# A hybrid state-space, attention and expert kernel: C reaches VectorE by DMA instead of through TensorE

### What is the reference?

```python
delta = softplus(xp[..., :1] * dt_w[:, 0] + dt_b)
Bm, Cm = xp[..., 1:1 + d_state], xp[..., 1 + d_state:]
dA = exp(delta[..., None] * A)
dBx = delta[..., None] * Bm[:, :, None, :] * xs[..., None]
h = dA_t * h + dBx_t                      # at each of 1024 tokens
y_t = einsum('bdn,bn->bd', h, C_t)
...
x = x + attn_a(layernorm(x)); x = x + ffn(layernorm(x))
x = x + attn_b(layernorm(x)); x = x + ffn(layernorm(x))
# ffn: h = gelu(tokens @ w1[e]); out = h @ w2[e]; weighted sum of the top 2 of 8 experts
```

### What does the change do?

C is no longer spread by TensorE. ScalarE copies the raw B and C rows of the next batch row once more, into the first 32 partitions of `piX`; one DMA puts the C rows into DRAM, and for each state one DMA reads a row of 4 KB 128 times into the one SBUF tile `ctile`, as soon as the C multiply of the state before is done. VectorE's C multiply is one instruction instead of two. B has two banks, and a state's two spreads are issued after the fourth or the eighth unit of the slot, one state ahead. The bank that this frees goes to the experts (four instead of three), `hid` holds three experts' halves instead of four, and the fourth expert's first matmuls now follow the first expert's second ones. SyncE's other transfers are placed among the C loads.

```diff
-        hid = sb("hid", [P, GE, FC, BANK])
+        hid = sb("hid", [P, GE - 1, FC, BANK])
+        ctile = sb("ctile", [P, T])
         piX = sb("piX", [P, T])
+        bc_raw = piX[0:NBC, :]
...
-        bc_bank = [ps(f"bc_bank{i}", [P, BANK]) for i in range(3)]
-        ffn_bank = [ps(f"ffn_bank{i}", [P, BANK]) for i in range(3)]
+        bc_bank = [ps(f"bc_bank{i}", [P, BANK]) for i in range(2)]
+        ffn_bank = [ps(f"ffn_bank{i}", [P, BANK]) for i in range(4)]
...
+        IN_USE, OUT_USE, GROUP_USES = (0, 2, 4, 7), (6, 9, 10, 11), 12
...
 # SyncE
+            def store_c(b):
+                sp.wait_ge(c_raw, (b + 1) * TH)
+                if b >= 2:
+                    sp.wait_ge(c_in, 16 * NS * (b - 1))
+                sp.dma_start(c_rows[b % 2], bc_raw[NS:NBC, :]).then_inc(c_stored, 16)
+            def load_c(b, n):
+                if n == 0:
+                    sp.wait_ge(c_stored, 16 * (b + 1))
+                sp.wait_ge(c_done, NS * b + n)
+                sp.dma_start(ctile[:, :], c_rows[b % 2][n:n + 1, :].to_broadcast([P, T])).then_inc(c_in, 16)
...
             for i in range(NB + 3):
-                if has(i, 3):
-                    store(i)
-                if has(i, 0) and has(i, 1):
-                    load_residual(i)
-                if has(i, -2):
-                    load(i + 2, i)
+                for s, slot in enumerate(SLOTS):
+                    if slot == "A1" and has(i, 3):
+                        store(i)
+                    if slot == "A1" and has(i, -1):
+                        store_c(i + 1)
+                    if slot == "A2" and has(i, 0) and has(i, 1):
+                        load_residual(i)
+                    if slot == "A3" and has(i, -2):
+                        load(i + 2, i)
+                    if has(i, 0):
+                        load_c(i, 2 * s)
+                        load_c(i, 2 * s + 1)
 # GpSimd, sum_states
-                pool.wait_ge(bc_free, 1 + BC_USES * b + 2 * TH * (n + 1))
+                pool.wait_ge(c_done, NS * b + n + 1)
 # ScalarE, prep_high
+                nc.scalar.activation(bc_raw[:, th * BANK:(th + 1) * BANK], prep_bank[0:NBC, :], ACT.Copy).then_inc(c_raw, 1)
 # VectorE
             def times_c(b, q, n):
+                j = NS * b + n
                 h = hs[n % 2]
-                dve.wait_ge(scanned, NS * b + n + 1)
-                for th in range(TH):
-                    cols = slice(th * BANK, (th + 1) * BANK)
-                    u = 2 * TH * n + TH + th
-                    dve.wait_ge(bc_full, BC_USES * b + u + 1)
-                    nc.vector.tensor_tensor(h[:, :, cols], h[:, :, cols],
-                                            bc_bank[u % 3][:, :].unsqueeze(1).to_broadcast([P, DH, BANK]),
-                                            ALU.mult).then_inc(bc_free, 1)
+                dve.wait_ge(scanned, j + 1)
+                dve.wait_ge(c_in, 16 * (j + 1))
+                nc.vector.tensor_tensor(h[:, :, :], h[:, :, :], ctile[:, :].unsqueeze(1).to_broadcast([P, DH, T]),
+                                        ALU.mult).then_inc(c_done, 1)
 # TensorE
+            def spread(j):
+                b, n = j // NS, j % NS
...
+                r = slice(2 * NBC * (b % 2), 2 * NBC * (b % 2 + 1))
+                for th in range(TH):
+                    u = TH * j + th
+                    pe.wait_ge(bc_free, max(u, 1))
+                    nc.tensor.matmul(bc_bank[u % 2][:, :], sel[r, n:n + 1].to_broadcast([2 * NBC, P]),
+                                     bcs[r, th * BANK:(th + 1) * BANK], start=True, stop=True).then_inc(bc_full, 1)
...
                     for unit in range(8):
-                        ahead = 8 * s + unit + AHEAD
-                        uses = range(AHEAD + 1) if ahead == AHEAD else range(ahead, min(ahead + 1, BC_USES))
-                        if has(i, 0):
-                            for use in uses:
-                                spread(i, q, use // (2 * TH), use % (2 * TH))
-                        if experts and unit < 4:
-                            expert_in(i, f, g, 2 * unit)
-                            expert_in(i, f, g, 2 * unit + 1)
-                        if experts and unit >= 4:
-                            expert_out(i, f, g, unit - 4)
+                        if experts and unit in (0, 1, 2, 4):
+                            expert_in(i, f, g, (0, 1, 2, None, 3)[unit])
+                        if experts and unit in (3, 5, 6, 7):
+                            expert_out(i, f, g, (3, 5, 6, 7).index(unit))
                         chains(q, i, slot, mslot, unit)
+                        if unit == 3 and has(i, 0):
+                            spread(NS * i + 2 * s + 1)
+                        if unit == 7 and NS * i + 2 * s + 2 < NS * NB:
+                            spread(NS * i + 2 * s + 2)
```

More of the change, by code:

```diff
@@ L56, in hybrid_kernel @@
     GROUPS = NE // GE * TH
+    c_rows = [nc.dram_tensor(f"c_rows{i}", (NS, T), F32, kind="Internal").ap() for i in range(2)]
     assert C == P and DH == 2 and FC == 2 and TH == 2 and NE == 8 and NBC == 32
@@ L203, in hybrid_kernel @@
         hc_added = sem("hc_added")
+        c_raw = sem("c_raw")
+        c_stored = sem("c_stored")
+        c_in = sem("c_in")
+        c_done = sem("c_done")
         x_scaled = sem("x_scaled")
@@ L216, in hybrid_kernel @@
         gap_exp = sem("gap_exp")
-        ffn_full = [sem(f"ffn_full{i}") for i in range(3)]
-        ffn_free = [sem(f"ffn_free{i}") for i in range(3)]
+        ffn_full = [sem(f"ffn_full{i}") for i in range(4)]
+        ffn_free = [sem(f"ffn_free{i}") for i in range(4)]
         headw_ready = sem("headw_ready")
@@ L229, in hybrid_kernel @@
         N_LOADS = 16
-        BC_USES = 2 * TH * NS
+        IN_USE, OUT_USE, GROUP_USES = (0, 2, 4, 7), (6, 9, 10, 11), 12
         P_CONV = TH
@@ L264, in group_use, with bank_full, bank_kept @@
             return rows(i, 1) * GROUPS + rows(i, 3) * GROUPS + (g + (GROUPS if f == 0 and has(i, 3) else 0))
+        def bank_full(i, f, g, u):
+            return group_use(i, f, g) * (GROUP_USES // 4) + u // 4 + 1
+        def bank_kept(i, f, g, u):
+            return bank_full(i, f, g, u) + 1
         def adds_done(i, f, g, v):
@@ L332, in load @@
                 sp.wait_ge(xn_ready, b)
+                sp.wait_ge(c_stored, 16 * b)
                 if has(i, 2):
@@ L348, in store @@
                 sp.dma_start(out[i - 3].rearrange("(b p) c -> p b c", p=P), xres[(i - 3) % 3][:, :, :]).then_inc(stored, 16)
+            def store_c(b):
[8 more added lines that the diff above has]
+                sp.dma_start(ctile[:, :], c_rows[b % 2][n:n + 1, :].to_broadcast([P, T])).then_inc(c_in, 16)
+            store_c(0)
             load(1, 0)
             for i in range(NB + 3):
-                if has(i, 3):
-                    store(i)
-                if has(i, 0) and has(i, 1):
-                    load_residual(i)
-                if has(i, -2):
-                    load(i + 2, i)
+                for s, slot in enumerate(SLOTS):
[10 more added lines that the diff above has]
+                        load_c(i, 2 * s + 1)
             sp.wait_ge(stored, 16 * NB)
@@ L426, in add_expert @@
                 G = group_use(i, f, g)
-                u = GE * FC + v
+                u = OUT_USE[v]
                 th = v % TH
                 xb = xres[(i - (3 if f else 1)) % 3]
-                pool.wait_ge(ffn_free[u % 3], G * 4 + (u // 3 + 2))
+                pool.wait_ge(ffn_free[u % 4], bank_kept(i, f, g, u))
                 if G > 0 or v >= TH:
@@ L490, in prep_high @@
                 act.wait_ge(prep_full, PREP_USES * b + P_BC + th + 1)
+                if th == 0 and b > 0:
+                    act.wait_ge(xn_ready, b + 1)
+                nc.scalar.activation(bc_raw[:, th * BANK:(th + 1) * BANK], prep_bank[0:NBC, :], ACT.Copy).then_inc(c_raw, 1)
                 nc.scalar.activation(bcs[2 * NBC * q:2 * NBC * q + NBC, th * BANK:(th + 1) * BANK], prep_bank[0:NBC, :],
@@ L559, in weigh_expert, with gelu @@
                     act.wait_ge(xr_added[th], adds_done(i, f, g, v) - 16 * (GE // TH))
-                act.wait_ge(ffn_full[u % 3], G * 4 + (u // 3 + 1))
+                act.wait_ge(ffn_full[u % 4], bank_full(i, f, g, u))
                 for tb in range(QB):
-                    last = nc.scalar.activation(wout_tmp[v][:, tb, :], ffn_bank[u % 3][:, tb * C:(tb + 1) * C], ACT.Copy,
+                    last = nc.scalar.activation(wout_tmp[v][:, tb, :], ffn_bank[u % 4][:, tb * C:(tb + 1) * C], ACT.Copy,
                                                 scale=wt[f][:, th * QB + tb, e:e + 1])
[L564 to L570, removed]
+                last.then_inc(ffn_free[u % 4], 1)
+            def gelu(i, f, g, v, fc):
+                u = IN_USE[v] + fc
+                if v == GE - 1 and fc == 0:
+                    act.wait_ge(ffn_full[OUT_USE[0] % 4], bank_full(i, f, g, OUT_USE[0]))
+                act.wait_ge(ffn_full[u % 4], bank_full(i, f, g, u))
```

(66 more changed lines are left out.)

### Where does the old version spend its time?

One profiled execution on the slowest core, in us unless ns is written; L12 is line 12 of the kernel. 1 busy time (PEld: TensorE's weight loads), 2 busy tenths in 40 slices (PEclk: granted clock), 3 DMA queues, 4 the chain that ended last, 5 costly groups with the idle time before them and its releaser, 6 DMA issues. The chain is left out here.

```text
span 2060.3 us, 21024 instructions
## 1 busy us (share of the span) xinstructions
PE 1689.5 (82%) x7218; PEld 1003.8 (49%) x7218; DVE 1606.8 (78%) x2247; ACT 1297.3 (63%) x2317; POOL 511.6 (25%) x445
## 2 busy tenths in 40 slices
PE   5464368866888999789987999799978998999987
PEld 2121133543454655554554655454555555676665
DVE  2799999889898988897889988997888999323220
ACT  1544425753657767576857677575857676676766
POOL 0001310350125213331225113331225222222212
PEclk9575568976889999999989999899989999999999
DMA  3155445664555757466656666465646776443334
GB/s 84 36 117 102 92 94 106 123 132 97 103 97 100 141 113 138 92 120 120 123 98 115 131 121 130 92 123 112 123 88 127 143 153 123 82 77 57 62 67 78
DMA packets 83674, 218.03 MB, mean 106 GB/s; under 512 B 7229, under 2 KB 33904, under 8 KB 67184
## 3 DMA queue, kind: packets, MB, share of 16 engines
q0 software_dynamic: 55296, 201.35, 51.8%
q1 hardware_dynamic: 28272, 15.34, 2.6%
HBM read 11.14 MB, written 4.19 MB: 7 GB/s over the span
## 5 line engine op out<-in xcount | busy, mean ns | idle before, releaser
L817 DVE TENSOR_TENSOR_SCAN hs<-dA,hs 128x1024 f32<-128x1024 f32 x256 | 607.6, 2415 | 3.1
L1141 PE MATMUL ffn_bank<-fnT,w1s 128*128 128x512 f32 x1024 | 546.9, 660 | 49.4 <-ACT hid L569 34.2
L1153 PE MATMUL ffn_bank<-w2s,hid 128*128 128x128 f32 x4096 | 525.5, 285 | 0.0
L1153 PEld LDWEIGHTS ffn_bank<-w2s,hid 128*128 128x128 f32 x4096 | 489.0, 196 | 54.5 <-issue 54.5
L1105 PE MATMUL bc_bank<-bcs,sel 64*128 64x512 f32 x512 | 279.7, 554 | 235.3 <-DVE hs L828 201.5
L569 ACT ACTIVATE hid<-ffn_bank 128x512 f32<-128x512 f32 x512 | 296.0, 597 | 187.3 <-PE ffn_bank L1141 185.8
L433 POOL DMA_DIRECT2D xres<-wout_tmp x256 | 243.1, 994 | 681.1 <-ACT wout_tmp L562 634.0
L562 ACT ACTIVATE wout_tmp<-ffn_bank,wt 128x128 f32<-128x128 f32 x1024 | 290.8, 380 | 141.7 <-PE ffn_bank L1153 138.2
L807 DVE TENSOR_TENSOR hs<-du,bc_bank 128x1024 f32<-128x1024 f32 x256 | 303.2, 1216 | 78.6 <-PE bc_bank L1105 77.7
L1105 PEld LDWEIGHTS bc_bank<-bcs,sel 64*128 64x128 f32 x512 | 104.0, 206 | 486.4 <-DVE hs L828 224.3
L406 POOL DMA_DIRECT2D ypost<-hs x128 | 117.2, 916 | 820.2 <-DVE hs L828 812.6
(11 more groups left out here) (146 smaller groups left out, 1236.0 us busy)
## 6 DMA issues: line engine op xcount, KB each, us to landing
ypost<-hs POOLq DMA_DIRECT2D x128, 1024.0 KB, 7.1
xres<-wout_tmp POOLq DMA_DIRECT2D x256, 256.0 KB, 5.2
piX<-in_x SPq DMA_DIRECT2D x8, 512.0 KB, 6.5
xres<-in_x SPq DMA_DIRECT2D x8, 512.0 KB, 7.5
out<-xres SPq DMA_DIRECT2D x8, 512.0 KB, 3.2
w1s<-in_w SPq DMA_DIRECT2D x1, 1024.0 KB, 6.7
dA<-in_in_w SPq DMA_DIRECT2D x1, 256.0 KB
dA<-in_out_w SPq DMA_DIRECT2D x1, 128.0 KB
```

Of the source, the lines that this page charges most:

```text
L817: last = nc.vector.tensor_tensor_scan(h[:, dh, :], dA[(n + q) % 3][:, dh, :], h[:, dh, :], 0.0, ALU.mult, ALU.add)
L1141: nc.tensor.matmul(ffn_bank[u % 3][:, :], w1s[:, e, fc * P:(fc + 1) * P], fnT[f][:, th * BANK:(th + 1) * BANK], start=True, stop=True).the ...
L1153: last = nc.tensor.matmul(ffn_bank[u % 3][:, tb * C:(tb + 1) * C], hid[:, v, fc, tb * P:(tb + 1) * P], w2s[:, e, fc, :], start=(fc == 0), ...
```

### How fast was the old version?

| | us |
|---|---|
| time, median of 3 runs | 2058.95 (2058.64 to 2062.77) |
| the profiled execution | 2062.03, span 2060.3 |
| busy: TensorE, VectorE, ScalarE, GpSimd | 1689.5, 1606.8, 1297.3, 511.6 |
| mean granted TensorE clock | 0.889 of full |

### What was predicted before the run?

VectorE and TensorE, both nearly full, were taken to hold each other up, with VectorE the bound after the change; 2059 - 90 - 21 - 5 + 26 = 1969 us, range 1915 to 2065 us.

### Faster or slower?

Change in run time: +1.1%.

The changed kernel takes 2081.76 us (median of 4 runs, 2079.09 to 2086.85) against 2058.8 us before (median of 4); the ratio is 1.0112, interval 1.0087 to 1.0136. The profiled execution took 2080.85 us, its span is 2079.0 us, and the mean granted TensorE clock is 0.866 (0.889 before).

A forecast was written before the change was run, and what follows sets the result against it.

The forecast's parts named there:

- 90 of VectorE's waits: Rows 1 to 7: of 120 us that VectorE idles before its B and C multiplies, 90 us were to go.
- 21 of the C multiply: VectorE's C multiply: one SBUF instruction of 2268 ns for two of 1217 ns, 128 times, was to save 21 us.
- 5 by a fourth expert bank: Three steps behind the states: with four banks one expert can start before the last weighing, saving about 5 us.
- 26 for the C load: Reloading the single C tile within 7.4 us: some states wait, 0.2 us on average, costing 26 us.
- The tight rotation of three banks: Three banks, four spreads per state: VectorE waits 34.2 us over two rows, TensorE 201.5 us over the run.
- 142 us less of TensorE work: TensorE's spreads of B and C: two of four per state go, 256 x 0.55 = 142 us.
- the strongest way to a slowdown: C load shares DMA engines with the add, lands in 8.5 to 9 us: 2109 us; slower overall had chance 0.20.
- TensorE's clock: Weaker brake: fewer matmuls could lower the granted clock towards 0.80 and lengthen each; no size or own chance given.
- the reading of the bounds: Rows 1 to 7: VectorE (178 to 181 of 200 us) and TensorE (176 to 179) hold each other up.

### Why was the prediction wrong?

The forecast took from 2059 us: 90 of VectorE's waits, 21 of the C multiply and 5 by a fourth expert bank, and added 26 for the C load. That is 1969 us; the changed kernel took 2081.8.

- **The main cause of the slowdown is the order of the expert matmuls.** The forecast gave the four expert banks a small gain, 5 us, since one expert could start before the last weighing, and had no term for the order that came with them. That order costs about 55 us: with the change otherwise whole and the order put back (four banks, room for all four experts' hidden halves) the kernel took 2025.08 us, ratio 0.9829, against 2080.45 us for the new order. Both had the first expert weights in place of the second ones, which alone costs nothing (2080.45 against 2081.76 us). This is the step that failed: it looked at the bank that the next expert's first matmul needs, and not at the one that the third expert's second matmuls need. They need the bank of the first expert's output, which ScalarE weighs behind all eight GELUs and a table load of 1.28 us. TensorE stood 74.6 us before its second matmuls, 49 times, and 0.0 us before the change. Of these, 22.3 us lie behind the last scan, where TensorE sets the pace with 265 us of work in 311. The others delay TensorE in the rows with states, 1510 us long against 1480 in the old order; VectorE waits longer there for the head logits of attention (32.4 us against 16.3; 30.3 in the kernel before) and for B (36.4 against 31.4). That the one causes the other is read from the waits, not tested by itself, and no run parts the order of the matmuls from the room for three experts' hidden halves that it came with.

- **The fourth bank by itself was sized right.** With three expert banks in the old order the kernel took 2032.61 us, ratio 0.9865; with four, 2025.08 us, 0.9829. The 7.5 us between them are hardly more than the noise of the two; 5 were forecast. Behind the last scan the two needed 293 and 286 us, the kernel before 296.

- **The tight rotation of three banks was a real cost, but too much of it was given back.** The forecast took 90 us away of 120 that VectorE was said to wait for B and C, an estimate from two rows of the batch. Over the whole run these waits were 93 us (77.7 + 15.6), so hardly more than it took away. VectorE's idle time before the two multiplies fell from 98.3 to 60.0 us, 38 us, and to 51.7 with the old expert order. In the changed kernel 36.4 us of it are still for TensorE, whose spread stands behind expert matmuls in its fixed order, and 18.9 us are for the add to `ypost`. With the expert order put back the whole change was worth 34 us (2059.2 to 2025.1 us), against 90 forecast.

- **The C multiply in one SBUF instruction was to save 21 us and cost 12.** Two things were off. First, it was priced against 2 x 1217 ns, but two halves in a row overlap: the 128 pairs were busy 301.5 us, about 2.35 us a pair. At its median of 2292 ns (2268 were forecast) the single instruction saves 8 us, and with GpSimd's operations cut short it was busy just these 293.4 us. Secondly, eight of the 128 overlap a GpSimd tensor operation and last up to 6.42 us, 20.1 us in all, which makes 313.4 us. The halves that read PSUM lasted 1209 to 1224 ns, every one, although 28 of them met such an operation. The price came from a row that no GpSimd operation had lengthened. On the Trainium skill's page "GPSIMD Engine Reference", section "8. Key points", GpSimd shares its SBUF interfaces with VectorE and contends with VectorE instructions that have two SBUF inputs; the traces agree, for the form with one input in PSUM is never longer and the C multiply with both in SBUF was longer all eight times that it met such an operation.

- **VectorE operations beside GpSimd's were a cost that the forecast left out.** Those that met one were 74.9 us over their medians before and 104.6 us after. The C multiply brought 20.1 us, and one kind of the routing's small operations, from 225 to 852 ns on average, another 20 us; the scans lost 9 us less than before, some small ones too. With GpSimd's tensor operations cut short the kernel before took 1983.73 us and the changed kernel 1984.75 us, level: some 20 us of the changed kernel's deficit hang on them. The routing's part is how the two engines' work happened to line up, and what moved it isn't shown.

- **Where 142 us less of TensorE work went.** In the rows with states (1511 us before, 1510 after) VectorE's idle time fell by 24 us and its busy time rose by 23. With the old expert order its idle time fell by 58 us and its busy time rose by 27, and the rows took 1480 us. The forecast had taken 90 from the one and 21 from the other.

- **The C load, the risk that the forecast feared, cost nothing that the runs show.** The sum put 26 us on it, and it was the strongest way to a slowdown, with loads landing in 8.5 to 9 us. They landed in 4.3 us although the 1 MB add starts at the same event; VectorE stood 4.1 us in all before its C multiplies. The crowding hit the add instead, 7.1 to 9.0 us, and even this is free in the changed kernel: with the load cut to 4 KB the add landed in 7.1 us and the kernel took 2081.85 us.

- **TensorE's clock is not the cause.** The granted clock over the rows with states fell from 0.91 to 0.88, between the levels of 1.2 and 2.4 GHz, while TensorE was busy 1157 us there instead of 1299. The experts' matmuls didn't get longer with it (653 and 284 ns on average, 660 and 285 before), and with the old expert order the clock was 0.87 in a kernel 55 us faster.

- **Right was the reading of the bounds, without its size:** VectorE and TensorE hold each other up, and the change helps once the order lets it, by 30 us with three expert banks (2062.6 to 2032.6 us) and by 34 with four. The forecast of 1969 us would have been missed by 56 us even so; the C multiply (33 us) and the waits before the two multiplies (43 us), less the 26 us of the C load that never came, make about 50 of them.

### What carries over to other kernels?

Before reordering matmuls around a bank pool, list for each use modulo the number of banks which instruction of the other engine frees it and what stands ahead of that in its program; here one bank more came with an order in which a second matmul waits for ScalarE's last work of the slot, and that cost 55 us. When a VectorE instruction moves from a PSUM to an SBUF operand, add to its median what it can wait beside GpSimd's operations (here 20 us over 128 instructions), and price what it replaces by busy time, not by the mean of instructions that overlap each other. When one change has two independent parts, time them apart: here a 1.7% gain was hidden under a 2.7% loss.

### What did the runs show of the hardware that I had not expected?

- VectorE operations with all operands in SBUF can last until the GpSimd tensor operation beside them ends, or begin their work only then: the scan up to 7.39 us (median 2.28), the C multiply up to 6.42 us (median 2.29), a routing operation of 225 ns 852 on average. Of the 53 long ones in the two traces, 24 ended within 0.1 us of a GpSimd operation's end and 28 one duration of their own behind it. The form with one operand in PSUM stayed within 15 ns in the kernel before, where 50 of them met a GpSimd tensor operation. In that kernel GpSimd has 45 such operations, 181 us; cutting them short took 79 us off it (2062.6 to 1983.7 us) and 81 us off VectorE's busy time.
- Two 128x1024 multiplies in a row, each 1217 ns by its own row, are busy 2.35 us together.
- A DMA that spreads one 4 KB row of DRAM to 128 partitions lands in 4.3 us beside a 1 MB add, where plain 512 KB loads of the kernel before took 4.3 to 8.0 us in the stretch read; the add is the one that pays, 7.1 to 9.0 us.
